# Last token block of a transformer layer kernel: residual and LayerNorm of six of eight pieces summed by TensorE in PSUM, x2 loaded early, eight stores in place of four

## The chip, the cores and the metric

The kernel runs on the 8 cores of one Trainium2 chip. Each core gets its own 2048 of 16384 tokens and all the weights; the cores exchange nothing. The metric is the device time of the slowest core in microseconds.

## The reference

```python
def reference(x, Wqkv, bqkv, Wout, bout, w_gate, w_up, w_down):
    x = x + layernorm(attn(layernorm(x)))        # attention over the 32 heads of one token
    x = x + layernorm(ffn(layernorm(x)))         # ffn: (silu(x @ Wg.T) * (x @ Wu.T)) @ Wd.T
    return x                                     # (4, 4096, 2048), float32; hidden size 8192
```

LayerNorm has no learned scale: (x - m) / sqrt(v + 1e-5). What is changed lies in the second line: the LayerNorm of the ffn's output y2, and the sum with x2, the result of the first line.

## The kernel before

Data are held transposed: features on the 128 partitions, tokens along the columns. A core's 2048 tokens are 4 windows (NW) of 512 tokens (W), and 32 chunks of 64 tokens for the attention. A feature tile is 128 features; there are 16 (NFT, NDT). One list of slots g orders the work of all engines: in each slot each engine issues a part of the attention and of the ffn. The ffn of a window is 192 groups (GRP) of 16 matmuls of 128x128 by 128x512: 128 groups of gate and up (gate_up, L446) and 64 of down (down, L467). Each group uses one 512 KB weight tile out of a ring of five buffers (w_sb), loaded by SP's queue (load_w, L374), which waits for the group five before it. The slot TAIL is the first behind the last window. In the last window the attention is over.

The down groups write y2 tile by tile to PSUM; ACT copies each to bf16 in xn2_sb[w % 2] and squares it (y2_out, L650 and L655), and PE sums both over the features with a matrix of ones (y2_stats, L479 and L483). Behind the window's last tile, moments4 (ACT, L668 and L670), variance4 (DVE, L941 and L944) and rstd4 (ACT, L629 and L676) give mean and 1/std of each token, as a4. finish (DVE) then makes the result in 8 pieces of two feature tiles, 128x1024 each: multiply by a4 (L953), subtract b4 = mean * a4 (L955; b4 itself is L952), add x2 and write float32 (L958) to stage, the upper half of gated_sb. The three instructions of a piece wait for one another. For the last window all eight pieces are issued one after another, with nothing beside them.

x2 is held in DRAM (x2w, bf16, by chunks). residual(w) (SP, L386) loads a window's 2 MB to x2r, a part of gated_sb, and for that waits until the window's last group is done (L385). store (SP, L391) writes 1 MB, two pieces, to the output yT each, four for a window. SP issues in order: in the slot TAIL comes residual(3), then the four stores as the pieces become ready.

PSUM has eight banks of 128x512 float32: fps 0 to 3 (ffn; 0 and 1 hold the statistics of y2), cps 0 and 1, qps and sps (attention). cps, qps and sps are out of use behind the attention, and xn2_sb[0] behind finish of window 2, which falls in slots 2 to 7 of window 3.

## Time and profile before

| | us |
|---|---|
| median of two runs | 3528.93 (3528.66 to 3529.21) |
| the profiled execution | 3531.37 |
| its span, slowest core (3) | 3529.8 |
| span of the other cores | 3516.9 to 3529.3 |
| PE busy, slowest core | 3326.8 (94%) |
| DVE busy | 2546.1 (72%) |
| ACT busy | 1903.3 (54%) |
| POOL busy | 147.9 (4%) |
| mean granted TensorE clock | 0.977 |

Times in the rows below are us from the start of the span unless marked ns; PE is the matmul engine, PEld its weight load, DVE VectorE, ACT ScalarE, SPq the DMA issues of SyncE. The busy time of a matmul row is its latency (0.38 us for 512 columns); matmuls overlap, so their pace is read from starts. PEclk is the granted clock of TensorE, 1.00 being 2.4 GHz and 0.50 1.2 GHz. DMA share is the busy share of the core's 16 DMA engines.

### The profile page before, as it was taken

How to read it: one execution, taken by the hardware profiler on the slowest of the kernel's cores; microseconds unless marked ns; L12 is line 12 of the kernel's file. 1: busy time of each engine (PE TensorE's matmuls, PEld its weight loads, DVE VectorE, ACT ScalarE, POOL GpSimd, SP SyncE). 2: the span in 40 equal slices, each digit the busy share in tenths (PEclk: the TensorE clock that was granted, in tenths of full speed). 3: DMA queues.
4: the chain of work that ended last, by engine and by line, in shares of the span. 5: the costliest groups of instructions: out<-in, count | busy, mean ns of one | idle time of the engine just before them, and what ended most of it. 6: DMA issues, size and time to landing. Idle time of an engine off the chain costs nothing.

```text
span 3529.8 us, 56705 instructions; the slowest of 8 cores (3516.9 to 3529.8 us)
## 1 busy us (share of the span) xinstructions
PE 3326.8 (94%) x19656; PEld 1586.1 (45%) x19656; DVE 2546.1 (72%) x2894; ACT 1903.3 (54%) x2299; POOL 147.9 (4%) x286
## 2 busy tenths in 40 slices
PE   5777789999999999999999999999999999999996
PEld 4555534444444444444444444444444444444442
DVE  6888877889988899888998899888988532112002
ACT  7888855666655555666655555666655322222000
POOL 1111000000001100000000000000000000000000
PEclk9888899999999999999999999999999999999998
DMA  9999998788757789888844455444444465444444
GB/s 118 115 117 115 130 171 196 185 195 194 191 125 126 130 191 222 189 194 194 194 136 131 126 164 178 136 138 133 135 133 128 136 192 187 155 150 155 149 145 141
DMA packets 161321, 550.71 MB, mean 156 GB/s; under 512 B 17240, under 2 KB 17264, under 8 KB 161040
## 3 DMA queue, kind: packets, MB, share of 16 engines
q1 hardware_dynamic: 120528, 409.08, 38.3%
q0 software_dynamic: 40512, 138.00, 28.4%
q8 instruction: 163, 2.67, 0.3%
q14 instruction: 118, 0.97, 0.1%
HBM read 659.77 MB, written 125.83 MB: 223 GB/s over the span
## 4 chain that ended last, share of the span: by engine, by line
PE 76%; DVE 10%; issue 7%; ACT 5%; DMA 2%; DVEq 0%; ACTq 0%; POOL 0%; SPq 0%; POOLq 0%
PE fps L446 45%; PE fps L467 20%; PE cps L511 3%; DVE es_sb L852 3%; PE sps L572 2%; DVE es_sb L822 2%; PE fps L527 2%; DMA w_sb<-wc 2%; ACT es_sb L750 2%; PE qps L549 2%; PE qps L555 1%; DVE zs_sb L833 1%; ACT gated_sb L750 1%; DVE zs_sb L830 1%; PE qps L561 1%
## 5 line engine op out<-in xcount | busy, mean ns | idle before, releaser
L446 PE MATMUL fps<-xn_sb,w_sb 128*128 128x512 bf16 x8192 | 1817.4, 380 | 19.7 <-DMA w_sb<-wc 15.5
L446 PEld LDWEIGHTS fps<-xn_sb,w_sb 128*128 128x128 bf16 x8192 | 785.1, 98 | 990.1 <-issue 81.6
L467 PE MATMUL fps<-gated_sb,w_sb 128*128 128x512 bf16 x4096 | 913.3, 379 | 0.0
L750 ACT ACTIVATE es_sb<-es_sb 128x4096 bf16<-128x4096 bf16 x239 | 862.0, 3607 | 25.7 <-DVE es_sb L822 25.5
L467 PEld LDWEIGHTS fps<-gated_sb,w_sb 128*128 128x128 bf16 x4096 | 389.7, 98 | 482.0 <-issue 30.5
L852 DVE TENSOR_TENSOR es_sb<-es_sb,u_sb 128x4096 bf16<-128x4096 bf16 x239 | 547.8, 2292 | 25.7 <-DVE u_sb L848 1.1
L822 DVE TENSOR_TENSOR es_sb<-q_sb,kd_sb 128x4096 bf16<-128x4096 bf16 x239 | 545.9, 2285 | 14.9 <-PE cps L511 14.7
L629 ACT ACTIVATE e_sb<-fps 128x512 f32<-128x512 f32 x256 | 152.2, 594 | 730.0 <-PE fps L446 729.9
L863 DVE TENSOR_TENSOR m_sb<-m_sb,fps 128x512 bf16<-128x512 bf16 x256 | 174.9, 683 | 350.2 <-ACT m_sb L643 350.0
L833 DVE TENSOR_TENSOR zs_sb<-zs_sb 128x1024 bf16<-128x1024 bf16 x570 | 267.8, 470 | 60.7 <-DVE zs_sb L833 0.9
L856 DVE TENSOR_TENSOR es_sb<-es_sb 128x2048 bf16<-128x2048 bf16 x189 | 231.5, 1225 | 20.3 <-DVE es_sb L852 0.9
L650 ACT ACTIVATE xn_sb<-fps 128x512 bf16<-128x512 f32 x64 | 38.0, 594 | 358.3 <-PE fps L467 358.3
L830 DVE TENSOR_TENSOR zs_sb<-es_sb 128x2048 bf16<-128x2048 bf16 x189 | 230.1, 1218 | 0.0
L511 PE MATMUL cps<-es_sb,wout_sb 128*64 128x512 bf16 x1156 | 173.4, 394 | 45.7 <-DVE es_sb L852 29.8
L874 DVE TENSOR_TENSOR gated_sb<-m_sb,fps 128x512 bf16<-128x512 bf16 x256 | 175.6, 686 | 44.9 <-PE fps L446 40.2
L643 ACT ACTIVATE m_sb<-e_sb 128x512 bf16<-128x512 f32 x256 | 161.6, 631 | 39.4 <-ACT e_sb L629 3.0
L549 PE MATMUL qps<-ind_sb,brow_sb 24*128 24x512 bf16 x251 | 99.7, 397 | 82.2 <-ACT kd_sb L732 59.1
L629 ACT ACTIVATE e_sb<-e_sb 128x512 f32<-128x512 f32 x256 | 161.7, 632 | 24.1 <-ACT e_sb L629 0.7
L629 ACT ACTIVATE rz_sb<-zf_sb 128x128 bf16<-128x128 bf16 x190 | 57.6, 303 | 212.5 <-DVE zf_sb L837 212.3
L941 DVE TENSOR_TENSOR gated_sb<-mean_sb 128x512 f32<-128x512 f32 x4 | 2.7, 686 | 229.5 <-ACT mean_sb L668 229.5
L527 PE MATMUL fps<-es_sb,ident_sb 128*128 128x128 bf16 x1600 | 127.5, 253 | 0.0
L572 PE MATMUL sps<-xs_sb,ones_sb 128*128 128x128 bf16 x1536 | 111.6, 231 | 12.7 <-ACT xs_sb L708 12.7
(84 smaller groups left out, 1797.6 us busy)
## 6 DMA issues: line engine op xcount, KB each, us to landing
w_sb<-wc SPq DMA_DIRECT2D x716, 512.0 KB, 3.9
wc<-wgH POOLq DMA_DIRECT2D x64, 512.0 KB, 18.8
wc<-wuH POOLq DMA_DIRECT2D x64, 512.0 KB, 19.0
wc<-wdH POOLq DMA_DIRECT2D x64, 512.0 KB, 8.1
w_sb<-wdH POOLq DMA_DIRECT2D x52, 512.0 KB, 5.2
yT<-gated_sb SPq DMA_DIRECT2D x16, 1024.0 KB, 6.8
xs_sb<-xH POOLq DMA_DIRECT2D x32, 256.0 KB, 11.2
x2w<-xs_sb SPq DMA_DIRECT2D x32, 256.0 KB, 6.3
```

The costliest lines, as they stand in the source:

```text
L446: mm = t.matmul(out=fps[(i + 2) % 4].ap(), lhsT=w_sb[n % RING].ap()[:, ft * 128:(ft + 1) * 128], rhs=xn2_sb[w % 2].ap()[:, ft * W:(ft + 1) ...
L467: mm = t.matmul(out=fps[2 + dt % 2].ap(), lhsT=w_sb[n % RING].ap()[:, sh * 128:(sh + 1) * 128], rhs=gated[:, h * W:(h + 1) * W], start=(h ...
L511: mm = t.matmul(out=jt(cps[b].ap()[64 * par:64 * par + 64, :]), lhsT=wout_sb.ap()[:, 64 * par:64 * par + 64], rhs=es4(g)[:, j, 16 * b + pa ...
L527: mm = t.matmul(out=jt(fps[g % 2].ap()[:, 0:2 * TS]), lhsT=ident_sb.ap(), rhs=es4(g)[:, :, e, :], start=(e == 0), stop=(e == 31))
L572: mm = t.matmul(out=sps.ap()[:, 2 * TS * at:2 * TS * (at + 1)] .rearrange("p (a t) -> p a t", a=2), lhsT=ones_sb.ap(), rhs=xs[:, r:SQ + 1: ...
L629: a.activation(**kw).then_inc(sem["act_chain"], 1)
L750: a.activation(out=es, in_=es, func=AF.Exp, scale=0.125).then_inc(sem["exp_done"], 1)
L822: v.tensor_tensor(out=es4(g), in0=q.unsqueeze(2).broadcast_to([128, 2, 32, TS]), in1=kd.unsqueeze(1).broadcast_to([128, 2, 32, TS]), op=AL ...
L830: link(v.tensor_add(out=zs, in0=es[:, :, 0:16, :], in1=es[:, :, 16:32, :]))
L833: link(v.tensor_add(out=zs[:, :, 0:n, :], in0=zs[:, :, 0:n, :], in1=zs[:, :, n:2 * n, :]))
L852: v.tensor_tensor(out=es, in0=es, in1=u, op=ALU.mult).then_inc(sem["p_done"], 1)
L856: v.tensor_add(out=es[:, 0, :, :], in0=es[:, 0, :, :], in1=es[:, 1, :, :]).then_inc(sem["pre_done"], 1)
```

## The change

For the last window finish is replaced by last_finish (DVE), last_sums (PE) and copies (ACT). Of the eight pieces, 0 to 5 (ON_PE = 6) get only the multiplication by a4 on DVE. For each of their twelve feature tiles PE adds three products with the identity matrix in one PSUM bank: x2, b4 (now with its sign turned) and the multiplied y2. ACT copies the bank to stage as float32. Five banks take turns. Pieces 6 and 7 stay on DVE with three instructions; the order is 0, 1, 2, 6, 3, 4, 5, 7. Ahead of the sums PE runs 24 matmuls (WARM) whose result nobody reads. The last window's x2 is loaded to xn2_sb[0] in slot 16 of that window, by last_residual, instead of in TAIL. Its output goes out in eight stores of 512 KB, issued in the same order, instead of four of 1 MB. For windows 0 to 2 only a semaphore of b4 differs.

```diff
@@ -38,6 +38,9 @@
 FINISH_IN = {2: (0,), 3: (1,), 4: (2, 3), 5: (4,), 6: (5, 6), 7: (7,)}
 FINISH_TILES = 24
 STORE_IN = {5: 0, 6: 1, 8: 2, 9: 3}
+ON_PE = 6
+LAST_ORDER = (0, 1, 2, 6, 3, 4, 5, 7)
+WARM = 24
 FIRST = -2 * STEPS
 END = TAIL + 13
 RING = 5
@@ -267,6 +270,14 @@
 
     sums = sps.ap()[:, 0:4 * TS].rearrange("p (l a t) -> p l a t", l=2, a=2)
 
+    x2l = xn2_sb[NW % 2].ap()
+    x2lv = x2l.rearrange("p (s f t) -> p f s t", s=SPW, f=NFT)
+    last_banks = [t.ap() for t in (fps[2], fps[3], cps[0], cps[1], qps)]
+
+    def last_stage(f, n=1):
+
+        return stage[:, f * W:(f + n) * W]
+
     def es4(g):
         return es_bufs[es_buffer(g)].rearrange("p (j e t) -> p j e t", j=2, e=32)
 
@@ -282,16 +293,16 @@
 
     sem = {n: nc.alloc_semaphore(n) for n in (
 
-        "wk_in", "wq_in", "wv_in", "wout_in", "ind_in", "ident_in", "bias_in", "bo_in", "brow_in", "x2r_in",
-
-        "ffn_mm", "z_mm", "ctx_mm", "qkv_mm", "stat_mm", "y2stat_mm",
+        "wk_in", "wq_in", "wv_in", "wout_in", "ind_in", "ident_in", "bias_in", "bo_in", "brow_in", "x2r_in", "x2l_in",
+
+        "ffn_mm", "z_mm", "ctx_mm", "qkv_mm", "stat_mm", "y2stat_mm", "last_mm",
 
         "act_chain", "exp_done", "rz_done", "sig_done", "y2_done", "sq4_done", "qkv_out",
-        "ao_done", "sq_done", "msq_done", "rstd_done", "mean4_done", "ex4_done", "rstd4_done",
+        "ao_done", "sq_done", "msq_done", "rstd_done", "mean4_done", "ex4_done", "rstd4_done", "last_out",
 
         "const_done", "brow_done", "dve_chain", "s_done", "z_done", "u_done", "p_done", "pre_done",
         "t1_done", "gated_done", "var_done", "stat_free", "x2_done", "xn2_done", "xn1_done",
-        "var4_done", "fin_done")}
+        "var4_done", "fin_done", "b4_done", "mul_done")}
     for i in range(4):
         sem[f"y_out{i}"] = nc.alloc_semaphore(f"y_out{i}")
     for i in range(XR):
@@ -386,6 +397,22 @@
                 s.dma_start(out=x2r.rearrange("p (s c) -> p s c", s=SPW),
                             in_=x2v[:, SPW * w:SPW * (w + 1), :]).then_inc(sem["x2r_in"], 16)
 
+            def last_residual():
+                for b in range(XR):
+                    s.wait_ge(sem[f"x2_out{b}"], 16 * len(range(b, NS, XR)))
+                s.wait_ge(sem["fin_done"], 8 * (NW - 1))
+                s.dma_start(out=x2l.rearrange("p (s c) -> p s c", s=SPW),
+                            in_=x2v[:, SPW * (NW - 1):, :]).then_inc(sem["x2l_in"], 16)
+
+            def last_store(b):
+                if b < ON_PE:
+                    s.wait_ge(sem["last_out"], 2 * b + 2)
+                else:
+                    s.wait_ge(sem["fin_done"], 8 * (NW - 1) + b - ON_PE + 1)
+                s.dma_start(out=yTv[:, 2 * b:2 * b + 2, (NW - 1) * W:],
+                            in_=last_stage(2 * b, 2).rearrange("p (f t) -> p f t", f=2)
+                            ).then_inc(sem[f"y_out{b // 2}"], 16)
+
             def store(w, b):
                 s.wait_ge(sem["fin_done"], 8 * w + 2 * b + 2)
                 s.dma_start(out=yTv[:, 4 * b:4 * b + 4, w * W:(w + 1) * W],
@@ -404,26 +431,30 @@
                 if k == 0 and 0 <= c < NS:
                     spill(c)
                 w, m = window_slot(g)
-                if w >= 1 and m in STORE_IN:
+                if 1 <= w < NW and m in STORE_IN:
                     store(w - 1, STORE_IN[m])
+                if w == NW - 1 and m == 16:
+                    last_residual()
+                if g == TAIL + 2:
+                    for b in LAST_ORDER:
+                        last_store(b)
                 for _, ww, i in groups_of(g + 2):
                     n = GRP * ww + i
                     if not direct(ww, i):
                         load_w(n)
                     if ww >= 1 and i == RING - 1:
                         residual(ww - 1)
-                if g == TAIL:
-                    residual(NW - 1)
             s.wait_ge(sem["bo_in"], 16)
             s.wait_ge(sem["brow_in"], 48)
-            s.wait_ge(sem["x2r_in"], 16 * NW)
+            s.wait_ge(sem["x2r_in"], 16 * (NW - 1))
+            s.wait_ge(sem["x2l_in"], 16)
             for b in range(RING):
                 last = GRP * NW - 1 - (GRP * NW - 1 - b) % RING
                 s.wait_ge(sem[f"w_in{b}"], 16 * (last // RING + 1 - casts_into(last)))
             for b in range(XR):
                 s.wait_ge(sem[f"x2_out{b}"], 16 * len(range(b, NS, XR)))
             for b in range(4):
-                s.wait_ge(sem[f"y_out{b}"], 16 * NW)
+                s.wait_ge(sem[f"y_out{b}"], 16 * (NW + 1))
 
         @block.tensor
         def _(t):
@@ -581,6 +612,29 @@
                     for l, d, at in parts_of(kind, c):
                         if l == ln:
                             stats(kind, c, l, d, at)
+
+            def last_sums():
+                t.wait_ge(sem["stat_free"], len(phase))
+                for i in range(WARM):
+                    t.matmul(out=sps.ap(), lhsT=ident_sb.ap(), rhs=wqkv_sb.ap()[:, 0:W],
+                             start=True, stop=True, skip_group_check=True)
+                t.wait_ge(sem["ao_done"], NS)
+                t.wait_ge(sem["qkv_out"], 8 * NS)
+                t.wait_ge(sem["x2l_in"], 16)
+                for f in range(2 * ON_PE):
+                    out = last_banks[f % 5]
+                    if f >= 5:
+                        t.wait_ge(sem["last_out"], f - 4)
+                    t.matmul(out=out.rearrange("p (s t) -> p s t", s=SPW), lhsT=ident_sb.ap(),
+                             rhs=x2lv[:, f, :, :], start=True, stop=False, skip_group_check=True)
+                    if f == 0:
+                        t.wait_ge(sem["b4_done"], NW)
+                    t.matmul(out=out, lhsT=ident_sb.ap(), rhs=b4_sb.ap(),
+                             start=False, stop=False, skip_group_check=True)
+                    t.wait_ge(sem["mul_done"], f // 2 + 1)
+                    t.matmul(out=out, lhsT=ident_sb.ap(),
+                             rhs=xn2_sb[(NW - 1) % 2].ap()[:, f * W:(f + 1) * W],
+                             start=False, stop=True, skip_group_check=True).then_inc(sem["last_mm"], 1)
 
             t.wait_ge(sem["const_done"], 1)
             for g in range(FIRST, END):
@@ -619,6 +673,7 @@
                     stats_in(g, "st3", "A", 3)
                 if g == TAIL:
                     y2_stats(NW - 1, NDT - 1)
+                    last_sums()
 
         @block.scalar
         def _(a):
@@ -782,6 +837,11 @@
                     moments4(w - 1)
                 if w >= 1 and m == 1:
                     rstd4(w - 1)
+                if w == NW and m == 2:
+                    for f in range(2 * ON_PE):
+                        a.wait_ge(sem["last_mm"], f + 1)
+                        a.activation(out=last_stage(f), in_=last_banks[f % 5], func=AF.Copy
+                                     ).then_inc(sem["last_out"], 1)
                 c = chunk_in(g, "sq1")
                 if c is not None:
                     squares(1, c + 3)
@@ -949,7 +1009,9 @@
                 y3 = y.rearrange("p (f t) -> p f t", f=2)
                 if b == 0:
                     v.wait_ge(sem["rstd4_done"], w + 1)
-                    link(v.tensor_mul(out=b4_sb.ap(), in0=mean4_sb.ap(), in1=a4_sb.ap()))
+                    v.tensor_mul(out=b4_sb.ap(), in0=mean4_sb.ap(), in1=a4_sb.ap()
+                                 ).then_inc(sem["b4_done"], 1)
+                    v.wait_ge(sem["b4_done"], w + 1)
                 link(v.tensor_tensor(out=y3, in0=y3, in1=over_f(a4_sb.ap(), 2), op=ALU.mult))
                 linked()
                 link(v.tensor_tensor(out=y3, in0=y3, in1=over_f(b4_sb.ap(), 2), op=ALU.subtract))
@@ -960,6 +1022,32 @@
                     .rearrange("p (f s t) -> p f s t", f=2, s=SPW),
                     in0=y.rearrange("p (f s t) -> p f s t", f=2, s=SPW),
                     in1=x2rv[:, 2 * b:2 * b + 2, :, :], op=ALU.add).then_inc(sem["fin_done"], 1)
+
+            def last_mul(b):
+                y3 = xn2_sb[(NW - 1) % 2].ap()[:, b * 2 * W:(b + 1) * 2 * W].rearrange(
+                    "p (f t) -> p f t", f=2)
+                return v.tensor_tensor(out=y3, in0=y3, in1=over_f(a4_sb.ap(), 2), op=ALU.mult)
+
+            def last_finish():
+                v.wait_ge(sem["rstd4_done"], NW)
+                v.scalar_tensor_tensor(out=b4_sb.ap(), in0=mean4_sb.ap(), scalar=-1.0, in1=a4_sb.ap(),
+                                       op0=ALU.mult, op1=ALU.mult).then_inc(sem["b4_done"], 1)
+                for b in LAST_ORDER:
+                    if b < ON_PE:
+                        last_mul(b).then_inc(sem["mul_done"], 1)
+                        continue
+                    y = xn2_sb[(NW - 1) % 2].ap()[:, b * 2 * W:(b + 1) * 2 * W]
+                    y3 = y.rearrange("p (f t) -> p f t", f=2)
+                    link(last_mul(b))
+                    v.wait_ge(sem["b4_done"], NW)
+                    linked()
+                    link(v.tensor_tensor(out=y3, in0=y3, in1=over_f(b4_sb.ap(), 2), op=ALU.add))
+                    linked()
+                    v.wait_ge(sem["x2l_in"], 16)
+                    v.tensor_tensor(
+                        out=last_stage(2 * b, 2).rearrange("p (f s t) -> p f s t", f=2, s=SPW),
+                        in0=y.rearrange("p (f s t) -> p f s t", f=2, s=SPW),
+                        in1=x2lv[:, 2 * b:2 * b + 2, :, :], op=ALU.add).then_inc(sem["fin_done"], 1)
 
             e4 = stage[:, 0:W]
             v.memset(ones_sb.ap(), 1.0).then_inc(sem["const_done"], 1)
@@ -1013,9 +1101,11 @@
                     variance_in(g)
                 if not EDGE < g < EDGE + 3:
                     normalise_in(g)
-                if w >= 1:
+                if 1 <= w < NW:
                     for b in FINISH_IN.get(m, ()):
                         finish(w - 1, b)
+                elif w == NW and m == 2:
+                    last_finish()
 
     return nc
```

## Rows read from the trace of the kernel before

**Rows 1.** Spans and clocks and clocks by core: the slowest.

```profile
core 3: 3529.8 us, clock 0.977
```

**Rows 2.** Chain that ended last: start us, us, what.

```profile
3496.08 8.24 DMA gated_sb<-x2w
```

**Rows 3.** Timeline behind the last down group: start, us, engine, line, operation [idle before].

```profile
3497.61 0.38 PE L483 MATMUL fps<-sq_sb,ones_sb 128*128 128x512 bf16 x1 [0.40 <-ACT sq_sb L655]
3498.14 0.60 ACT L668 ACTIVATE mean_sb<-fps 128x512 f32<-128x512 f32 x1 [0.67 <-PE fps L483]
3498.63 0.59 ACT L670 ACTIVATE var_sb<-fps 128x512 f32<-128x512 f32 x1
...
3501.87 0.69 DVE L952 TENSOR_TENSOR b_sb<-mean_sb,a_sb 128x512 bf16<-128x512 f32 x1 [1.55 <-ACT a_sb L676]
3502.48 0.68 DVE L953 TENSOR_TENSOR xn_sb<-xn_sb,a_sb 128x1024 bf16<-128x1024 bf16 x1
3503.27 0.69 DVE L955 TENSOR_TENSOR xn_sb<-xn_sb,b_sb 128x1024 bf16<-128x1024 bf16 x1
3504.41 1.23 DVE L958 TENSOR_TENSOR gated_sb<-xn_sb,gated_sb 128x1024 f32<-128x1024 bf16 x1 [0.45 <-DMA gated_sb<-x2w]
```

**Rows 4.** The same timeline: last instructions of the second and the eighth piece.

```profile
3507.21 1.22 DVE L958 TENSOR_TENSOR gated_sb<-xn_sb,gated_sb 128x1024 f32<-128x1024 bf16 x1 [0.17 <-DVE xn_sb L955]
...
3523.98 1.22 DVE L958 TENSOR_TENSOR gated_sb<-xn_sb,gated_sb 128x1024 f32<-128x1024 bf16 x1 [0.17 <-DVE xn_sb L955]
```

**Rows 5.** The four last stores: SP's timeline, and median us to landing.

```profile
3508.51 17.14 SPq L391 DMA_DIRECT2D yT<-gated_sb  x4
...
yT<-gated_sb SPq DMA_DIRECT2D x4, 1024.0 KB, 4.2
```

**Rows 6.** Windows around the last store: us, busy by engine, PEclk, DMA share, GB/s.

```profile
3526.00:3526.50 0.50, 0.00 (x0) 0.00 (x0) 0.00 (x0) 0.00 (x0) 0.00 (x0) 0.50 0.63 238
3526.50:3527.00 0.50, 0.00 (x0) 0.00 (x0) 0.00 (x0) 0.00 (x0) 0.00 (x0) 0.50 1.03 393
...
3528.00:3528.50 0.50, 0.00 (x0) 0.00 (x0) 0.00 (x0) 0.00 (x0) 0.00 (x0) 0.50 1.03 381
3528.50:3529.00 0.50, 0.00 (x0) 0.00 (x0) 0.00 (x0) 0.00 (x0) 0.00 (x0) 0.50 0.86 320
```

**Rows 7.** PE's timeline: 64 matmuls of down, from the first start to the last end.

```profile
3474.68 13.98 PE L467 MATMUL fps<-gated_sb,w_sb 128*128 128x512 bf16 x64
```

**Rows 8.** Groups by form: the widest SCALAR_TENSOR_TENSOR (busy us, mean ns, idle before).

```profile
L887 DVE SCALAR_TENSOR_TENSOR b_sb<-sps,a_sb 128x128 bf16<-128x128 f32 x29 | 8.3, 286 | 1.9 <-ACT a_sb L694 0.9
```

**Rows 9.** The page's costliest groups: the context product.

```profile
L511 PE MATMUL cps<-es_sb,wout_sb 128*64 128x512 bf16 x1156 | 173.4, 394 | 45.7 <-DVE es_sb L852 29.8
```

**Rows 10.** A window behind PE's last matmul (columns as in rows 6).

```profile
3500.25:3500.50 0.25, 0.00 (x0) 0.00 (x0) 0.08 (x1) 0.08 (x1) 0.00 (x0) 0.50 1.05 410
```

**Rows 11.** Window 3: SP's x2 load, PE's chain there; x2w loads and weight loads to landing.

```profile
2827.14 0.37 SPq L386 DMA_DIRECT2D gated_sb<-x2w  x1
...
2829.93 70.15 PE fps L446 x325
...
DMA to landing us min/median/max: 8.2/9.6/14.1
...
DMA to landing us min/median/max: 3.4/3.7/4.9
```

**Rows 12.** Attention stretch: context products in PE's timeline, and the window of the second.

```profile
112.08 1.05 PE L511 MATMUL cps<-es_sb,wout_sb 128*64 128x512 bf16 x8 [1.14 <-DVE es_sb L852]
...
119.14 1.92 PE L511 MATMUL cps<-es_sb,wout_sb 128*64 128x512 bf16 x8
...
119.00:120.00 1.00, 1.00 (x8) 0.36 (x8) 1.00 (x1) 0.55 (x3) 0.00 (x0) 0.50 1.28 135
```

**Rows 13.** Last x2 loads: core 0's to landing, and core 5's issue.

```profile
gated_sb<-x2w SPq DMA_DIRECT2D x1, 2048.0 KB, 10.8
...
3493.98 0.37 SPq L386 DMA_DIRECT2D gated_sb<-x2w  x1
```

## The prediction

> **What bounds the kernel now.** I read the page's chain first: 76% of it is PE. Then the cores: the slowest is core 3, whose span of 3529.8 us is what I model; its execution took 3531.37 us, 1.6 us more than the span, and the unprofiled runs have a median of 3528.93 us, so I carry over a difference and not a level [rows 1]. The change touches only the last 30 us and one load, so I went on to the chain in order of time. PE's matmuls lead up to 3496.1 us; from there the chain goes through the 2 MB load of x2 (8.24 us, 3496.08 to 3504.32) and then through VectorE alone [rows 2]. In the timeline of that stretch the reader is to see three things. Before the pieces there is a short ladder of statistics that hands over from PE to ACT to DVE and ends where DVE takes over at 3501.87 us, with the b row [rows 3]. Then come eight pieces on DVE, 2.80 us apart (3507.21 - 3504.41), the last ending at 3523.98 + 1.22 = 3525.20 us [rows 3, 4]. Last come the stores: the four issues of SP span 3508.51 to 3525.65 us [rows 5], so the last starts near 3525.28 us and the span ends 4.5 us later. PE, the fastest engine of the kernel, stands still all that time, and the DMA engines are empty between the bursts [rows 6].
>
> So the end is PE's end + 33.7 us (3529.8 - 3496.08), of which 5.8 us are statistics, 23.3 us the b row and eight pieces, 0.4 us of waiting for x2 among them, and 4.6 us the last store.
>
> **Units for the sum.** A matmul of 512 columns starts every 0.216 us at the granted clock of 1.00: the 64 of one feature tile take 13.98 us from the first start to the last end, and (13.98 - 0.38)/63 is that [rows 7]. ACT's eviction of 128x512 starts 0.49 us after the one before it and lasts 0.60 us [rows 3]. A hand-over from PE to ACT costs 0.15 us (3497.61 + 0.38 to 3498.14) [rows 3]; one from DVE to SP's issue 0.08 us, since the second piece ends at 3508.43 and the issue is at 3508.51 [rows 4, 5]. A DVE instruction of 1024 bf16 columns that depends on nothing follows after 0.61 us (3501.87 to 3502.48) and is done after 0.68 us [rows 3]. One 1 MB store takes 4.2 us from issue to landing [rows 5]; its data flow at 381 to 393 GB/s with the 16 DMA engines full [rows 6]. At 385 GB/s 1.05 MB is 2.72 us, so 1.5 us are fixed: 0.9 us before the first byte (3525.28 to about 3526.2) and 0.6 us behind the last [rows 6]. Landing to the end of the span is 0.3 us. A 512 KB store is then 1.36 us of data.
>
> **Part 1, the DVE side.** The new b row is a SCALAR_TENSOR_TENSOR in place of a TENSOR_TENSOR. The trace has that form only up to 128 columns, at 286 ns; 384 more columns at the pace of the L952 row (0.69 us for 512) bring it to the same 0.69 us [rows 8, 3]. A bound above would be twice that, +0.7 us; below I see no gain. I take 0. It starts at 3501.87, the muls of pieces 0, 1, 2 at 3502.48, 3503.09, 3503.70. Piece 6 keeps its three instructions: 3504.31 to 3507.11, when the mul of piece 3 starts; it is done at 3507.79. Muls 4 and 5 start at 3507.72 and 3508.33, piece 7 at 3508.94, and its last instruction ends at 3508.94 + 0.79 + 0.87 + 1.23 = 3511.83. Six of eight pieces thus fall from 2.80 to 0.61 us: 6 x 2.19 = 13.1 us removed, and the 0.4 us wait for x2 with it, as x2 is long there. DVE ends 3525.20 - 3511.83 = 13.4 us earlier.
>
> **Part 2, the PE side.** 24 warming matmuls follow the last statistics matmul, which starts at 3497.61: 3497.83 to 3503.0 at 0.216 us each. They lie beside ACT and DVE, whose first product is ready only at 3503.16, so they cost 0.15 us: without them the x2 and b matmuls of tile 0 would have run already. The twelve tiles take three matmuls each, 0.65 us a tile. The third matmul of tile 0 starts at about 3503.45. Tile 6 would have its third at 3507.34 but waits for mul 3 (3507.79, and 0.1 for the hand-over as for DVE to SP), 0.55 us. The third of tile 11 starts at 3503.45 + 11 x 0.65 + 0.55 = 3511.15 and is done at 3511.5. ACT needs 0.49 us a tile, less than PE's 0.65, so it never lags, and five banks hide the return of a bank. The last eviction ends at 3511.5 + 0.15 + 0.6 = 3512.25. The x2 operand is read in eight segments of 64 columns; the context product reads its operand that way, at a mean of 394 ns against 380 for a plain one [rows 9, 7]. I take 0; the bound above is 14 ns x 12 = 0.2 us. The clock decides the units: without the warming it is down at 0.50 by 3500.25, 2.3 us after the end of PE's last matmul [rows 10, 3]. With 24 matmuls there PE has no such pause, and a pause of 0.40 us just before its last matmul did not bring it down at once [rows 3, 10]. I take 1.00 throughout.
>
> **Part 3, the stores.** Store 0 goes when tile 1 is evicted: third matmul at 3504.10, + 0.38 + 0.15 + 0.60 = 3505.22, issued 3505.3. First byte 3506.2. The others become ready at about 3506.6, 3507.9, 3507.2 (piece 6, queued behind piece 2, so 3508.3), 3509.75, 3511.05, 3512.3, and piece 7 behind piece 5 at 3512.7; SP spends 0.37 us an issue, none of it on the path. They are ready 1.3 us apart where each has 1.36 us of data, so the DMA engines are the bound from the first byte on: 3506.2 + 8 x 1.36 = 3517.1, + 0.6 + 0.3 = 3518.0. Were the queue never backed up, the last store alone would set the end: 3512.7 + 0.9 + 1.36 + 0.6 + 0.3 = 3515.9. I take 3518.0, because the engines were full in each burst already [rows 6].
>
> The Trainium skill (DMA: Bandwidth & Descriptors, sections Bandwidth and Anatomy of one DMA) advises DMAs of at least 1 MiB, and puts the fixed cost of one at about 2 us. That speaks against halving the stores; by its own fit of 2.0 us + bytes/436 GB/s a 1 MiB store is 4.4 us where the trace shows 4.2. It matters only if those fixed parts don't overlap; that is a rival below, priced from rows.
>
> **Part 4, the early load of x2.** It moves from 3496.08 us to slot 16 of the last window, near 3020 us, ahead of weight loads in SP's queue. Its wait for the finished pieces of the window before is met, since those fall in slots 2 to 7. Five weight buffers and 3.45 us a group (16 x 0.216) give a weight load 4 x 3.45 = 13.8 us; it lands in 3.4 to 4.9 us [rows 11], so about 9 us are spare. A 2 MB load is 5.4 us of data at 385 GB/s, and the same load at the start of this window, at 2827.14 us, left PE's matmuls without a break [rows 11]. Cost 0; the four old ones landed in 8.2 to 14.1 us [rows 11], so the bound above is 14.1 + 3.7 - 13.8 = 4.0 us.
>
> **Sum.** 3529.8 - 3518.0 = 11.8 us off the span, 0.3%. On the median: 3528.93 - 11.8, about 3517. The profiled execution would be near 3519.5.
>
> **Rivals.**
> *The clock falls anyway.* For it: in the attention stretch 8 context matmuls took 1.05 us and 7 us later 1.92 us at a granted 0.50, after short pauses of PE [rows 12]; the wait of tile 6 is another. Against it: PE is busy from 3497.8 on. At 0.50 a tile is 3 x 0.43 = 1.29 us: last third matmul near 3503.5 + 11 x 1.29 = 3517.7, evicted 3518.9, store 7 issued 3519.4, end 3522.6: a gain of 7.2 us, 3521.7.
> *Stores of a pair of cores share.* Core 0's x2 load landed in 10.8 us where core 3's took 8.2 [rows 13, 2]. The moving parts are 9.3 and 6.7 us, a ratio of 1.39; on 10.9 us of data that adds 4.2 us. Core 3 is last by 2.1 us over core 5 (x2 issued at 3493.98 [rows 13]), whose end would be 3518.0 - 2.1 + 4.2 = 3520.1. Time 3519.2. Against it: core 3's stores landed in 4.2 us each, beside seven cores that were at the same stage within 13 us [rows 5].
> *The fixed parts don't overlap.* Eight stores of 1.36 + 1.5 us from 3505.3: 3528.2, end 3528.5, a gain of 1.3 us: 3527.6, as good as no change. For it: the old trace never has two stores in flight. Against it: the 2 MB load and the weight loads behind it ran the engines full.
> *Slower.* The early x2 load starves the weight ring. It decides only if PE stalls longer than the tail gains, 11.8 us, so if a weight load takes 13.8 + 11.8 = 25.6 us to land at that place; then 3529 and more. The largest sum the rows allow is 17.8 us, a stall of 4.0 and a time of 3521.
> *Better than the sum.* The DMA queue is not backed up: end 3515.9, time 3515.0.
>
> **How the numbers follow.** Forecast 0.63 (its own range 3515.5 to 3518.5), clock 0.10, pair 0.11, fixed parts 0.05, slower 0.02, better 0.07, anything else 0.02. From 3514 to 3523 lie all but the fixed parts, the slower case and the rest, about 0.1, and a little noise: the two unprofiled runs differ by 0.55 us. Every one of these cases is within 2% (70 us), which is about what a measurement of this kernel tells from no change; so same 0.98, and 0.01 on each side.
>
> **What would show it.** Right: PE's granted clock at 1.00 to 3511 us; DVE's last instruction near 3511.8; ACT's twelve evictions 0.65 us apart with one gap at the seventh; the DMA share full from 3506 to 3517 us; no idle time of PE near 3020 us. Wrong: matmuls 0.43 us apart, dips of the DMA share between stores, a pause of PE in the last window, or the last store landing 3 us after its issue with the queue empty.

## The result, and the profile after

| | before | changed |
|---|---|---|
| median of all runs, us | 3532.2 (22 runs) | 3523.8 (24 runs) |
| ratio of the undisturbed runs | | 0.9972 (95%: 0.9964 to 0.9981) |
| profiled execution, us | 3531.37 | 3519.27 |
| its span, slowest core, us | 3529.8 (core 3) | 3517.7 (core 7) |
| spans of all cores, us | 3516.9 to 3529.8 | 3507.0 to 3517.7 |

The ratio says 9.9 us less (0.0028 x 3532.2), with an interval of 6.7 to 12.7. The forecast was 11.8 us less and 3517 us, inside that interval. In many executions one group of four cores ran at a lower granted clock and took hundreds of microseconds more; the ratio leaves those runs out, and of the profiles below I leave out cores with a mean clock under 0.976.

The cores page of the changed kernel:

```profile
core 5: 3507.0 us, clock 0.982
...
core 7: 3517.7 us, clock 0.979
```

Here is core 7's timeline behind its last down group, to be set beside [rows 3, 4, 5] of before (start, us, engine, line, operation, idle before):

```profile
3493.43 0.38 PE L514 MATMUL fps<-sq_sb,ones_sb 128*128 128x512 bf16 x1 [0.40 <-ACT sq_sb L710]
...
3493.65 5.34 PE L619 MATMUL sps<-wqkv_sb,ident_sb 128*128 128x512 bf16 x24
3493.96 0.60 ACT L723 ACTIVATE mean_sb<-fps 128x512 f32<-128x512 f32 x1 [0.67 <-PE fps L514]
...
3495.82 0.69 DVE L1004 TENSOR_TENSOR var_sb<-var_sb,gated_sb 128x512 f32<-128x512 f32 x1 [0.47 <-DVE gated_sb L1001]
...
3498.06 0.69 DVE L1033 SCALAR_TENSOR_TENSOR b_sb<-mean_sb,a_sb 128x512 bf16<-128x512 f32 x1 [1.55 <-ACT a_sb L731]
...
3498.67 2.49 DVE L1029 TENSOR_TENSOR xn_sb<-xn_sb,a_sb 128x1024 bf16<-128x1024 bf16 x4
...
3499.50 0.38 PE L635 MATMUL fps<-xn_sb,ident_sb 128*128 128x512 bf16 x1
...
3501.29 8.60 SPq L412 DMA_DIRECT2D yT<-gated_sb  x8
...
3504.10 0.38 PE L635 MATMUL fps<-xn_sb,ident_sb 128*128 128x512 bf16 x1 [0.56 <-DVE xn_sb L1029]
...
3506.73 1.23 DVE L1047 TENSOR_TENSOR gated_sb<-xn_sb 128x1024 f32<-128x1024 bf16 x1 [0.17 <-DVE xn_sb L1044]
...
3507.17 1.25 ACT L843 ACTIVATE gated_sb<-fps 128x512 f32<-128x512 f32 x2
3507.34 0.38 PE L635 MATMUL fps<-xn_sb,ident_sb 128*128 128x512 bf16 x1
```

The reader is to see that compute went as worked out. From the start of ACT's mean (3493.96) the b row comes 4.10 us later (3.73 forecast), the first product 5.54 later (5.31), DVE's last end 14.0 later (13.7), ACT's last end 14.5 later (14.1). The wait of tile 6 is 0.56 us where 0.55 was worked out. The surplus of 0.2 to 0.4 us comes from one pause, the 0.47 us ahead of L1004. Before, the same instruction followed the one ahead of it after 0.11 us (core 3; 3499.64 less 3498.84 and 0.69):

```profile
3498.84 0.69 DVE L941 TENSOR_TENSOR gated_sb<-mean_sb 128x512 f32<-128x512 f32 x1 [229.47 <-ACT mean_sb L668]
3499.64 0.69 DVE L944 TENSOR_TENSOR var_sb<-var_sb,gated_sb 128x512 f32<-128x512 f32 x1
```

What stretched is the transfer. Two cores of the same execution, in windows (us, busy by engine, PEclk, DMA share, GB/s). Core 5:

```profile
3494.00:3495.00 1.00, 1.00 (x6) 0.48 (x5) 0.83 (x2) 0.90 (x3) 0.00 (x0) 1.00 0.45 170
3495.00:3496.00 1.00, 0.91 (x5) 0.19 (x2) 1.00 (x2) 0.95 (x2) 0.00 (x0) 1.00 1.02 379
...
3500.00:3501.00 1.00, 0.07 (x1) 0.00 (x0) 0.32 (x1) 0.72 (x2) 0.00 (x0) 1.00 1.05 377
```

Core 7:

```profile
3502.50:3503.00 0.50, 0.50 (x4) 0.24 (x3) 0.50 (x1) 0.45 (x2) 0.00 (x0) 1.00 1.02 389
...
3507.50:3508.00 0.50, 0.22 (x2) 0.00 (x0) 0.46 (x1) 0.45 (x2) 0.00 (x0) 1.00 1.05 188
...
3513.00:3513.50 0.50, 0.00 (x0) 0.00 (x0) 0.00 (x0) 0.00 (x0) 0.00 (x0) 0.57 1.12 250
...
3514.00:3514.50 0.50, 0.00 (x0) 0.00 (x0) 0.00 (x0) 0.00 (x0) 0.00 (x0) 0.50 1.07 221
```

The DMA share is near 1 on both without a break. On core 5 the 4.19 MB go at some 378 GB/s in 11.1 us (3494.55 to 3505.67); on core 7 the rate falls to half for two stretches, and they take 14.1 us (about 3502.2 to 3516.35). So a share near 1 says that the engines are occupied, not what they move. Core 7's granted clock stays at 1.00 for as long as PE works (to 3507.72), and falls only near 3513.

**The measure used from here.** The cores reach their last group at times 8 to 13 us apart, so I compare the tail: from the start of ACT's last mean to the end of the core's span, on each core. Every run gives up to eight tails, free of what came earlier. Below, cores are taken in the pairs 0-1, 2-3, 4-5 and 6-7. A pair whose last means start within 4.3 us of each other is called close; a core whose neighbour starts 4.7 us away or more is called a lone core, though the stores of the two may still overlap.

| kernel | tails, cores 0 to 7, us |
|---|---|
| before | 34.1, 33.0, 31.6, 31.7, 31.6, 33.2, 31.6, 31.5 |
| changed | 24.3, 23.5, 23.3, 22.7, 20.8, 20.7, 23.5, 23.7 |

The means are 32.3 and 22.8, a difference of 9.5 us beside the 9.9 of the ratio. On core 3, which I modelled, the tail before was 31.66 us (3529.8 - 3498.14), and the forecast was 19.9 (3518.0 - 3498.14); the best cores have 20.7.

The early load is in place and PE did not stop for it. SP's timeline and the chain of core 7:

```profile
3016.81 0.37 SPq L404 DMA_DIRECT2D xn_sb<-x2w  x1
...
2825.76 438.57 PE fps L477 x2032
```

PE's chain of gate and up runs from 2825.76 for 438.57 us as one piece, across the load's place.

### The profile page after: what moved, and what is told of

It reads as the page before. It is cut to its first block, busy times and chain, and to the rows that moved or that the text cites. A ratio compares the mean times of both kernels' runs of the same rounds, so it can differ in the third digit from the quotient of the medians.

```text
span 3517.7 us, 56857 instructions; the slowest of 8 cores (3507.0 to 3517.7 us)
## 1 busy us (share of the span) xinstructions
PE 3343.7 (95%) x19716; PEld 1594.4 (45%) x19716; DVE 2534.9 (72%) x2882; ACT 1909.7 (54%) x2311; POOL 147.9 (4%) x286
## 4 chain that ended last, share of the span: by engine, by line
PE 73%; DVE 12%; issue 8%; ACT 4%; DMA 2%; DVEq 0%; ACTq 0%; POOL 0%; SPq 0%; POOLq 0%
PE fps L477 42%; PE fps L498 20%; DVE es_sb L912 3%; DVE es_sb L882 3%; PE cps L542 3%; PE sps L603 2%; PE fps L558 2%; PE qps L580 2%; ACT es_sb L805 1%; DVE zs_sb L893 1%; DMA w_sb<-wc 1%; DVE zs_sb L890 1%; PE qps L586 1%; PE qps L592 1%; DVE es_sb L916 1%
## 5 line engine op out<-in xcount | busy, mean ns | idle before, releaser
L477 PE MATMUL fps<-xn_sb,w_sb 128*128 128x512 bf16 x8192 | 1815.2, 380 | 19.7 <-DMA w_sb<-wc 11.1
L805 ACT ACTIVATE es_sb<-es_sb 128x4096 bf16<-128x4096 bf16 x239 | 861.8, 3606 | 21.9 <-DVE es_sb L882 21.5
L498 PEld LDWEIGHTS fps<-gated_sb,w_sb 128*128 128x128 bf16 x4096 | 389.7, 98 | 482.0 <-issue 30.5
L882 DVE TENSOR_TENSOR es_sb<-q_sb,kd_sb 128x4096 bf16<-128x4096 bf16 x239 | 546.0, 2285 | 14.5 <-PE cps L542 14.3
L916 DVE TENSOR_TENSOR es_sb<-es_sb 128x2048 bf16<-128x2048 bf16 x189 | 231.6, 1225 | 20.3 <-DVE es_sb L912 0.9
L684 ACT ACTIVATE e_sb<-e_sb 128x512 f32<-128x512 f32 x256 | 161.3, 630 | 24.1 <-ACT e_sb L684 0.7
```

Source lines behind the costliest of these rows:

```text
L477: mm = t.matmul(out=fps[(i + 2) % 4].ap(), lhsT=w_sb[n % RING].ap()[:, ft * 128:(ft + 1) * 128], rhs=xn2_sb[w % 2].ap()[:, ft * W:(ft + 1) ...
L498: mm = t.matmul(out=fps[2 + dt % 2].ap(), lhsT=w_sb[n % RING].ap()[:, sh * 128:(sh + 1) * 128], rhs=gated[:, h * W:(h + 1) * W], start=(h ...
L684: a.activation(**kw).then_inc(sem["act_chain"], 1)
L805: a.activation(out=es, in_=es, func=AF.Exp, scale=0.125).then_inc(sem["exp_done"], 1)
L882: v.tensor_tensor(out=es4(g), in0=q.unsqueeze(2).broadcast_to([128, 2, 32, TS]), in1=kd.unsqueeze(1).broadcast_to([128, 2, 32, TS]), op=AL ...
L916: v.tensor_add(out=es[:, 0, :, :], in0=es[:, 0, :, :], in1=es[:, 1, :, :]).then_inc(sem["pre_done"], 1)
```

## The experiments

**One part alone: x2 early.** The kernel before, with the load of the last window moved:

```diff
-                if g == TAIL:
-                    residual(NW - 1)
+                if w == NW - 1 and m == 16:
+                    last_residual()
```

> The kernel before with one part of the change: the last window's x2 is loaded in slot 16 of that window to xn2_sb[0]; the pieces stay on VectorE and the four stores of 1 MB stay. By the tail I mean, on each core, the time from the start of ACT's mean (L668 in the kernel before) to the end of the span: 31.7 us on core 3 before, 34.1 on core 0. My theory (the load costs nothing in window 3 and was behind up to 3 us of waiting on cores whose load was slow): tail 31.2 to 31.6 us on every core, the spread between cores gone, no idle time of PE near 3020 us, time 0.5 to 2 us below before. Rival (the load starves the weights): PE idle for some us near 3020 us, time above before.

Measured: tails 31.3, 31.3, 31.3, 31.4, 31.3, 31.4, 31.3, 31.4 us; ratio 0.9993 (0.9982 to 1.0003). The spread of before, 31.5 to 34.1, is gone: it was the wait for x2. In the kernel before, DVE waited 3.0, 1.7 and 2.0 us for it on cores 0, 1 and 5 and 0.4 to 0.5 us on the others, 1.1 us on a mean. Core 0's wait there:

```profile
DVE gated_sb L958 <- DMA gated_sb<-x2w: 3.0, 1, 3.0
```

PE's chain near the load (at 3029.59 us on core 0 of this run) is unbroken:

```profile
3025.93 10.74 PE fps L456 x49
...
3036.73 10.74 PE fps L456 x49
```

The mean of the eight tails fell by 0.9 us, where the sum of the prediction had credited only core 3's 0.4. The rival of the starving weights falls. In the whole time the effect can't be told from none.

**One part alone: eight smaller stores.** The kernel before, with

```diff
+                if g == TAIL + 2:
+                    for b in range(8):
+                        last_store(b)      # 512 KB each, as soon as its piece is done
```

in place of the last window's four.

> The kernel before with one part of the change: eight stores of 512 KB in the last window, each issued as its piece is done, in place of four of 1 MB. Theory (a store's fixed part is 1.5 us and overlaps other stores; only the last one's data are on the path): tail 1.4 us shorter than before, 30.1 to 30.4 us where x2 is not late, and 0 to 2.5 us more where it is. Rival (smaller stores are slow, each pays its fixed part): tail as before or longer.

Measured: tails 30.1, 30.5, 31.9, 30.0, 30.2, 32.1, 30.2, 31.4 us; ratio 0.9998 (0.9986 to 1.0009). Where x2 was not late (cores 0, 3, 4 and 6) the tail is 30.0 to 30.2, 1.3 to 1.5 us less than 31.5, as forecast from half a store's data. The whole time shows nothing of it. A store alone in its queue lands in 2.8 us (the median of core 0's eight), where a fixed 1.5 us and 1.36 us of data give 2.9: the split of [rows 5, 6] holds at half the size.

**Four stores of 1 MB in the changed kernel.**

```diff
-                    for b in LAST_ORDER:
-                        last_store(b)
+                    for q in range(4):
+                        last_store(q)      # pieces 2q and 2q + 1, 1 MB
```

> The changed kernel with four stores of 1 MB, two pieces each, in place of eight of 512 KB. Theory (the 16 DMA engines are the bound once the first store flows, and a store's fixed part overlaps the next one's data): the first store leaves one pair of tiles later, about 1.3 us, and the others late too since pieces 6 and 7 end the row; data end with a full queue, so the tail is 1 to 3 us longer than with eight stores. Rival (each store pays its fixed 1.5 us in turn): four stores save 4 x 1.5 = 6 us of it, tail 3 us or more shorter.

Measured on cores 2 to 7: tails 22.0, 22.0, 22.4, 22.5, 22.0, 22.0 us; ratio 0.9958 with a wide interval (0.9906 to 1.0010). The lowest is 1.3 us above the lowest with eight stores, as the theory has it, and the rival (6 us saved) falls: fixed parts overlap. Not expected: none of the six goes above 22.5, where eight stores have cores at 24.3. Cores 4 and 5, whose last means start within 0.03 us, are 0.4 to 0.5 us above the others; 6 and 7, 4.2 us apart, lose nothing. Core 4 holds its rate while it stores:

```profile
3515.00:3517.00 2.00, 2.00 (x11) 0.94 (x10) 1.90 (x4) 1.65 (x3) 0.00 (x0) 1.00 0.99 370
...
3521.00:3523.00 2.00, 0.00 (x0) 0.00 (x0) 0.00 (x0) 0.00 (x0) 0.00 (x0) 0.50 1.02 375
```

The work on PE, DVE and ACT is that of the changed kernel; only the size and the order of the stores differ (pieces upwards from 0 to 7).

**No warming.** The changed kernel with `WARM = 0`.

> The changed kernel with no warming matmuls (WARM = 0). Theory: the granted clock falls to 0.50 some 2.3 us after the last statistics matmul, about when DVE's variance ends, and the identity matmuls then start 0.43 us apart; twelve tiles of 1.29 us in place of 0.65 put the last eviction 6 to 7 us later unless the clock comes back within them, and the tail 2 to 5 us longer (the DMA queue, full with the warm clock, then has gaps that hide part). Rival (warming is not needed, since the stores are the bound anyway): tail within 0.5 us of the changed kernel.

Measured: tails 23.9, 25.4, 27.0, 27.0, 24.9, 24.8, 24.7, 23.8 us; the lowest is 3.1 us above the lowest with warming, and the mean 2.4 us above the mean (25.2 and 22.8). Windows of core 4:

```profile
3510.00:3511.00 1.00, 0.00 (x0) 0.00 (x0) 0.23 (x1) 0.63 (x1) 0.00 (x0) 0.93 0.03 8
3511.00:3512.00 1.00, 0.00 (x0) 0.00 (x0) 0.22 (x1) 0.63 (x1) 0.00 (x0) 0.50 0.00 0
...
3514.00:3515.00 1.00, 1.00 (x4) 0.43 (x3) 0.90 (x3) 0.50 (x1) 0.00 (x0) 0.50 0.00 0
...
3517.00:3518.00 1.00, 1.00 (x5) 0.40 (x3) 1.00 (x3) 0.32 (x2) 0.00 (x0) 0.65 1.03 393
3518.00:3519.00 1.00, 1.00 (x6) 0.49 (x5) 1.00 (x3) 0.86 (x2) 0.00 (x0) 1.00 0.13 45
```

PE's timeline there, before and after the clock comes back:

```profile
3514.02 0.63 PE L632 MATMUL fps<-b_sb,ident_sb 128*128 128x512 bf16 x1
3514.45 0.63 PE L635 MATMUL fps<-xn_sb,ident_sb 128*128 128x512 bf16 x1
...
3518.43 0.38 PE L632 MATMUL fps<-b_sb,ident_sb 128*128 128x512 bf16 x1
3518.64 0.38 PE L635 MATMUL fps<-xn_sb,ident_sb 128*128 128x512 bf16 x1
```

At a granted 0.50 the starts are 0.43 us apart and the first four evictions come 1.28 us apart; then the clock is back at 1.00 and they are 0.22 apart. So the price of a cold clock here was not the twelve slow tiles of my rival but three or four of them, as the clock came back while PE worked. Behind the mean's start the first store is issued 0.8 us later than with warming (8.17 for 7.33), and the last eviction ends 0.6 to 1.8 us later (15.1 to 16.3 for 14.5), where the rival in the prediction had 6.65 (3518.9 less 3512.25). The 3.1 us of the tail are more than that, and they are no clean price: on every core of this run the rate falls below 230 GB/s for a time, core 7, at 23.8 one of the lowest, included:

```profile
3517.00:3518.00 1.00, 0.00 (x0) 0.00 (x0) 0.00 (x0) 0.00 (x0) 0.00 (x0) 0.99 1.06 207
```

Warming pays; how much of the tail it saves on a lone core is not shown.

**Half of the output left out.** The first four of the last eight stores are not made; pieces 0, 1, 2 and 6 of the last window are missing from the output.

```diff
-                    for b in LAST_ORDER:
+                    for b in LAST_ORDER[4:]:
```

> The changed kernel without the first four of its eight last stores (pieces 0, 1, 2 and 6 of the last window stay unwritten, so a quarter of that window's output is missing twice over: half of it), the last four as they are. Theory (the DMA queue is the bound and cores that store at the same time slow one another): without the backlog the end is set by the last issue, some 11.2 + 0.4 us behind the start of the first product, tail 17.8 to 19 us on every core and the spread over the cores under 1.5 us, where the changed kernel has 20.7 to 24.3 us. Rival (the last eviction and the latency of the last store are the bound): tail the same as the changed kernel's lowest, 20.7 us.

Measured: tails 20.6, 20.7, 21.0, 21.1, 19.2, 19.2, 19.2, 19.2 us. All eight cores issue their first store 11.9 us behind the mean, so compute is the same on all; yet cores 0 to 3 are 1.4 to 1.9 us longer. With half of the stores gone a lone core saves 1.5 us (20.7 to 19.2), so the queue is the bound in the changed kernel, but only by that much. Core 3's windows show why its tail is longer:

```profile
3518.00:3520.00 2.00, 0.00 (x0) 0.00 (x0) 0.00 (x0) 0.00 (x0) 0.00 (x0) 1.00 1.06 355
3520.00:3522.00 2.00, 0.00 (x0) 0.00 (x0) 0.00 (x0) 0.00 (x0) 0.00 (x0) 0.58 1.10 208
```

The means of cores 0 and 1 start 2.0 us apart, those of 2 and 3 0.7, those of 4 and 5 9.5 and those of 6 and 7 10.2. So the cores of the close pairs are slowed even here, with four stores in the order 3, 4, 5, 7, which never goes back. My 17.8 to 19 us was missed by every core, by 0.2 us on the lone ones, and the spread is 1.9 us where I had under 1.5.

**x2 as late as before, the rest changed.** last_residual() moved back to TAIL.

> The changed kernel with the last window's x2 loaded as late as before (behind the last down group), still to xn2_sb[0]. Tail: from the start of ACT's last mean to the end of the span, 20.7 to 24.3 us on the changed kernel's cores. Theory: the load lands 8.2 to 10.8 us after its issue, 6.1 to 8.7 us behind the mean's start, where PE wants it 4.9 us behind; the first product, and all behind it, slips by 1.2 to 3.8 us, so tail 22 to 26 us and the time 1 to 4 us above the changed kernel. Rival (the stores are the bound and absorb it): tail within 0.5 us of the changed kernel's.

Measured: tails 28.7, 27.5, 21.3, 21.4, 24.9, 22.4, 23.6, 22.6 us; ratio 0.9983 (0.9973 to 0.9994), where the changed kernel has 0.9972. Waits of core 0 and of core 2:

```profile
PE fps L628 <- DMA xn_sb<-x2w: 3.9, 1, 3.9
...
PE fps L628 <- DMA xn_sb<-x2w: 1.1, 1, 1.1
```

PE waits 1.1 to 3.9 us for x2 on the eight cores, close to the range forecast (1.2 to 3.8). The tails run from 21.3 to 28.7 where I had 22 to 26; cores 0 and 1 are longer than any sum of mine gives. The mean tail is 24.0 us, 1.2 above the changed kernel's. With the old pieces the late load cost 0.9 us on a mean, so it was on the path there too; the new pieces want x2 sooner, and PE's wait for it is 2.2 us on a mean where DVE's was 1.1.

**All eight pieces on PE.** `ON_PE = 8`, order 0 to 7.

> The changed kernel with all eight pieces on TensorE (ON_PE = 8, order 0 to 7): sixteen tiles of 0.65 us on PE, eight multiplications on DVE, no piece of three DVE instructions. Theory (the DMA queue is the bound from the first byte on, 1.36 us a store): the first store leaves at the same time, products come 1.3 us apart without the stall of tile 6, the last eviction ends 2 us later than now at 16.5 us behind the mean, its store 0.9 + 1.4 + 1.0 us more: about 19.8 us, less than the 20.7 that the full queue gives, so the tail stays at 20.7 us where a core is alone and up to 24.3 where its neighbour stores too; no change that can be measured. Rival (the last product is the bound): tail 1.5 to 2 us longer on every core.

Measured: tails 21.9, 20.8, 21.0, 21.3, 21.6, 20.4, 20.2, 20.1 us. The mean is 20.9. The rival falls, and so does my "no change": the long tails of 23 to 24 us are gone, and the lowest are 0.5 us under 20.7. There is no ratio of whole times for this run.

**DVE's stream moved.** The changed kernel with

```diff
+            for i in range(16):
+                v.memset(a4_sb.ap()[:, i:i + 1], 1.0)
```

at DVE's start.

> The changed kernel with 16 one-column memsets on VectorE at the very start, which move every later DVE instruction by 16 places in its stream and touch nothing else. In the changed kernel DVE stands still 0.47 us ahead of the variance's second instruction (L1004) of the last window on every core, where the kernel before has 0.11 us; the same code, the same waits. Theory (it comes from the place in the instruction stream): the pause of 0.4 us is gone there or stands elsewhere, and the tail is 0.4 us shorter if it falls off the chain. Rival (it comes from what runs beside it, such as PE's warming): it stays at 0.47 us. Tail otherwise 20.3 to 24.3 us, a second sample of how it spreads over the cores.

Measured: tails 20.0, 20.0, 23.8, 24.1, 25.0, 25.1, 20.7, 20.1 us; ratio 0.9966 (0.9952 to 0.9980). Core 0's timeline:

```profile
3510.14 0.69 DVE L1001 TENSOR_TENSOR gated_sb<-mean_sb 128x512 f32<-128x512 f32 x1 [229.47 <-ACT mean_sb L723]
3510.94 0.69 DVE L1004 TENSOR_TENSOR var_sb<-var_sb,gated_sb 128x512 f32<-128x512 f32 x1
```

The pause is gone, in the presence of PE's warming, and it was there at 0.47 us in the kernel without warming, so the rival falls. The memsets run milliseconds earlier and nothing else was edited. That it is the place in DVE's stream that counts is the likely reading, and a row of the kernel before agrees: there the same instruction waited 0.5 us in one of the four windows, in the changed kernel in two. What such a place does is not shown. The lone tail is now 20.0 us; the forecast was 19.9. Of the 0.7 us gained, 0.24 (first store) to 0.37 us (last eviction) are the pause; the rest is open. The spread remains, and has moved: cores 4 and 5, the short pair of the first profile, are the longest here (25.1, above my 24.3), and 0 and 1 are short. Cores 5 and 0 in windows of 2 us (rate in the last column):

```profile
3516.00:3518.00 2.00, 0.71 (x4) 0.10 (x1) 0.95 (x1) 1.30 (x3) 0.00 (x0) 1.00 1.08 223
3518.00:3520.00 2.00, 0.00 (x0) 0.00 (x0) 0.00 (x0) 0.00 (x0) 0.00 (x0) 0.68 1.08 232
...
3520.00:3522.00 2.00, 2.00 (x11) 0.88 (x9) 1.72 (x4) 1.85 (x4) 0.00 (x0) 1.00 1.03 383
```

**Both edits together.** ON_PE = 8 with the order 0 to 7, and the 16 memsets.

> Two edits that helped, together: all eight pieces on TensorE (ON_PE = 8, order 0 to 7) and the 16 one-column memsets at DVE's start that move its stream. With the eight on PE alone, cores whose queue never dipped had a tail (start of ACT's last mean to the end of the span) of 20.1 to 20.4 us; with the memsets alone 20.0 us. Theory (two separate terms: 0.37 us of DVE's pause, and the last issue that comes after the last product): tail 19.7 to 20.1 us where the neighbour does not store, up to 22 us where it does, ratio to the kernel before 0.995 to 0.998. Rival (the full DMA queue alone sets the end, 0.9 + 11.1 + 1.3 us behind the first issue): tail 20.3 us or more on every core.

Measured: tails 20.0, 19.8, 20.6, 20.7, 20.6, 19.9, 20.6, 20.9 us; ratio 0.9968 (0.9955 to 0.9981). The theory holds for cores 0, 1 and 5 and for the bound of 22; core 4, whose neighbour starts 6.6 us later, has 20.6 all the same. The rival (20.3 us or more on every core) falls. The mean tail is 20.4 us against 22.8 for the changed kernel, and no core is above 21. In the time this does not show: the ratios of the changed kernel, of the one above and of this one (0.9972, 0.9966, 0.9968) lie within each other's intervals. It is the better tail, not a proven better kernel.

**The changed kernel again.** No edit.

> The changed kernel itself, unedited, beside the one above on the same chip: a second sample of its tail on eight cores. Theory (a core's tail is 20.7 us where its neighbour does not store at the time, and up to 4 us longer where it does, in pairs 0-1, 2-3, 4-5, 6-7): lowest tails 20.6 to 20.9 us, both cores of a pair long or both short, DMA busy share near 1 in both cases but 180 to 260 GB/s in the long ones; DVE's pause of 0.47 us ahead of the variance's second instruction on every core. Rival (the spread belongs to the core and not to the pair's timing): the same cores long as in the first profile, 0 to 3 and 6 and 7.

Measured on cores 0 and 1: tails 23.5 and 22.7 us, means 3.7 us apart, DVE's pause 0.47 us again. That agrees with the theory; two cores can't tell it from the rival. What speaks against the rival is the run with the memsets, where other cores were long.

**What spoils a pair: backlog or order?** The kernel with all pieces on PE and the memsets, and its first four stores held until tile 7 is evicted:

```diff
-                    s.wait_ge(sem["last_out"], 2 * b + 2)
+                    s.wait_ge(sem["last_out"], max(8, 2 * b + 2))
```

> The kernel with all eight pieces on TensorE and the memsets, with its first four stores held back until tile 7 is evicted, so that four stores stand in the queue at once. What is open: cores of a pair that reach their stores within 4.5 us of each other had tails of 22.7 to 25.1 us in the changed kernel, but only 20.6 to 20.9 us with all pieces on PE and the stores in the order 0 to 7, at 380 GB/s on both cores. Theory (several stores in the queue at once spoil the rate of both cores of a pair, dips to 180 to 260 GB/s): tail 23.5 to 24.5 us on a core alone (held 3.9 us), 2 us or more above that on cores of a pair within 4.5 us, with dips. Rival (it is the order of the pieces, with its jump to piece 6): no dips, pair tails within 1 us of the lone ones.

Measured on cores 2, 3, 6 and 7 of one execution: tails 24.6, 24.8, 25.5, 24.6 us; 2 and 3 are 5.9 us apart, 6 and 7 2.0. No core is more than 0.9 us above the lowest, with four stores in the queue from the start. The theory wanted 2 us and more; only one pair, 6 and 7, was close enough to test it.

The other way round, order 0, 1, 2, 6, 3, 4, 5, 7 with the memsets and at most two stores in flight:

```diff
+                        if k >= 2:
+                            s.wait_ge(sem[f"last_y{LAST_ORDER[k - 2]}"], 16)
                         last_store(b)
```

> The changed kernel (six pieces on PE, order 0, 1, 2, 6, 3, 4, 5, 7) with the 16 memsets of DVE's start, and at most two stores in flight: each is issued only when the one two before it has landed. Theory (the backlog of queued stores is what spoils the rate of a pair): tail 20 to 21.5 us on every core, no pair above 22 us, where the same kernel without the limit had 20.0 us alone and 23.8 to 25.1 us in pairs within 2.3 us. Rival (the order of the pieces): pairs within 4.5 us still at 23 us or more.

Measured: tails 23.8, 24.2, 23.5, 23.3, 27.3, 27.5, 25.7, 25.4 us, pairs 1.0, 3.7, 0.4 and 0.8 us apart. Windows of core 4:

```profile
3510.00:3512.00 2.00, 1.57 (x8) 0.68 (x7) 2.00 (x5) 1.27 (x3) 0.00 (x0) 1.00 1.06 255
...
3514.00:3516.00 2.00, 0.42 (x2) 0.00 (x0) 0.66 (x1) 1.06 (x2) 0.00 (x0) 1.00 1.11 217
3516.00:3518.00 2.00, 0.00 (x0) 0.00 (x0) 0.00 (x0) 0.00 (x0) 0.00 (x0) 1.00 1.04 194
```

With two stores at most, the rate still falls to 194 GB/s at a share of 1.04. A backlog of more than two stores is not needed for it; my theory falls. The tails themselves are not to be set beside those of the other versions, as the limit also leaves gaps between stores. For comparison, cores 2 and 3 of the version with the order 0 to 7, whose means start 0.9 us apart; core 2's windows, then core 3's:

```profile
3513.00:3515.00 2.00, 2.00 (x11) 0.88 (x9) 0.00 (x0) 1.85 (x4) 0.00 (x0) 1.00 1.02 379
...
3517.00:3519.00 2.00, 0.00 (x0) 0.00 (x0) 0.00 (x0) 0.16 (x1) 0.00 (x0) 1.00 1.05 365
```

```profile
3513.00:3515.00 2.00, 2.00 (x11) 0.91 (x10) 0.00 (x0) 1.85 (x4) 0.00 (x0) 1.00 1.02 378
...
3517.00:3519.00 2.00, 0.41 (x2) 0.00 (x0) 0.00 (x0) 1.06 (x2) 0.00 (x0) 1.00 1.06 381
```

Between the first and the last window of their stores both cores keep 349 to 381 GB/s.

## Why the prediction was right, and where not

The direction, the size (9.9 us measured for 11.8) and the range held, and the change is under 2%, as was given 0.98. Yet 3528.93 less 9.9 is 3519.0: outside the forecast's own range (3515.5 to 3518.5) and next to the 3519.2 of the rival of the pair, though the interval of the ratio (3516.2 to 3522.2) does not tell the two apart. By its own steps:

- **DVE side.** The new form costs 0.69 us, as taken. Muls follow one another at 0.60 us (2.49 us for four: three gaps and 0.68) for the 0.61 taken, and pieces 6 and 7 take what was taken for them. What was missing is a pause of 0.4 us, which the 16 memsets took away.
- **PE side.** Tile pace 0.65 us, the wait of tile 6 (0.56 for 0.55) and the clock at 1.00 were right, and the run without warming shows that the clock had to be bought. Its price when cold was over-sized in the rival: 12 slow tiles were assumed, three or four were slow, and the last eviction came 0.6 to 1.8 us later where the rival had 6.65. What that does to a lone tail is not shown, as every core of that run also lost time in its stores.
- **Stores.** Eight stores do overlap: the lone rate is 378 GB/s for the 385 taken. The bound is the full queue, as the prediction said; leaving half of the stores out shortened a lone core by 1.5 us. The advice of the Trainium skill (DMA: Bandwidth & Descriptors, Bandwidth) to keep DMAs at 1 MiB was weighed rightly as far as lone cores go: eight small stores end 1.3 us earlier there. On close pairs the 1 MB stores lost at most 0.5 us, where the small ones lost 2 to 3.6 in the changed kernel and up to 5 with the memsets.
- **The step that missed** is "3506.2 + 8 x 1.36 = 3517.1", the 10.9 us of data for all stores at full rate on every core. That term was mis-sized. On six of eight cores the tail is 2 to 3.6 us above the 20.7 of the other two, because the rate fell to half for some microseconds. In size this is the rival of the pair (0.11), priced at 4.2 us, and it came true on most cores; its mechanism, that both cores of a pair share, is not all of it, since cores 2 and 3 of the version in the order 0 to 7 both kept their rate.
- **A second term, mis-sized the other way**, brought the total back near the forecast, and that is luck. The old tail carried up to 2.6 us more of waiting for a slow x2 load on three cores, where I credited core 3's 0.4 us for all. On a mean of the cores the tail fell by 9.5 us: the old one was 0.6 us longer than core 3's 31.7, the new one 2.9 us longer than the 19.9 forecast.
- **The early load.** Free, as forecast; no break of PE. It is worth 0.9 us of the mean tail with the old pieces and 1.2 us with the new ones.
- The forecast for the profiled execution, 3519.5, met 3519.27, but by an accident of where each core stood: core 7's tail is 3.8 us longer than the 19.9 forecast, and it began 4.2 us earlier than core 3's had.

**What is shown, and what not, of the pairs.** In the three profiles of the changed order at full length (the changed kernel, its repeat on cores 0 and 1, and the one with the memsets) both cores of 0-1, 2-3, 4-5, 6-7 are always long or always short together. Those whose means start 0.3, 0.7, 2.3, 3.3, 3.7 and 4.3 us apart are long (22.7 to 25.1), those 4.7, 5.6 and 6.0 apart are short (20.0 to 20.8). This assumes that the spans of a pair begin together, which no view tells. A backlog of more than two stores is excluded as a condition. Of the two theories that leaves the order of the pieces. It agrees with the versions in the order 0 to 7 (at most 21.9 us), where all pieces come from PE, and with the four stores of 1 MB, which go upwards while the pieces come from PE and DVE as in the changed kernel; so moving the last two pieces to PE is not needed to be rid of the long tails. Against it stands the run with half of the stores, whose order 3, 4, 5, 7 only goes upwards and whose close pairs fell to half the rate. No run changed the order of eight stores alone. So the cause stays open.

## What to carry to other kernels

A tail that no engine's throughput sets is worth splitting over idle engines, and what ends it then is something that was cheap before: here 4.19 MB of output at 380 GB/s, so start the first store early and count bytes, not stores. Ask of each part what it is worth in the new version and not in the old: the early load is worth 0.9 us of the mean tail with the old pieces and 1.2 with the new ones; the clock, bought with 24 matmuls, 0.6 to 1.8 us at the last eviction. When the cores' ends scatter by more than the effect, measure the stretch itself on every core.

## What the hardware showed that was not expected

- A DMA share of 1.02 stood beside 389 GB/s and one of 1.05 beside 188 GB/s, on one core 5 us apart. Engines that are busy all the time can move half.
- DVE paused 0.47 us between two dependent instructions on all eight cores of the changed kernel, and 16 one-column instructions at the start of the program took it away.
- After a fall to 0.50 the clock came back to 1.00 while PE worked through the identity matmuls 0.43 us apart, between 3517 and 3518 us on core 4; the first of them behind the pause had started at 3512.61.
